# Batch 0's chain first in every engine, its softmax shift as a selection product, its rows in two halves

### Which function is being tuned?

```python
def _L0_xattn_ref(q, latent_kv, Wq, Wkv_expand, Wout):
    qp = q @ Wq.T
    kv = latent_kv @ Wkv_expand.T
    k, v = jnp.split(kv, 2, axis=-1)
    ...
    scores = jnp.einsum('bhqd,bhkd->bhqk', qh, kh) * inv_sqrt_d
    scores = jnp.where(causal, scores, jnp.finfo(scores.dtype).min)
    attn = jax.nn.softmax(scores, axis=-1)
    out = jnp.einsum('bhqk,bhkd->bhqd', attn, vh)
    ...
    return out @ Wout.T

def _L0_ffn_ref(hidden_states, gate_w, w_gate, w_up, w_down, sw_gate, sw_up, sw_down):
    scores = jax.nn.softmax(x @ gate_w.T, axis=-1)
    topk_w, topk_i = jax.lax.top_k(scores, K)
    ...
    gact = jax.nn.silu(jnp.einsum('ech,ehi->eci', xg, w_gate))
    mid = gact * jnp.einsum('ech,ehi->eci', xg, w_up)
    eout = jnp.einsum('eci,eih->ech', mid, w_down) * wbuf[..., None]
    ...
    shared = jax.nn.silu(x @ sw_gate) * (x @ sw_up) @ sw_down
    return (y + shared).reshape(b, s, h)

x = x + _L0_xattn_ref(_layernorm(x, axis=-1), ctx_512, L0_xattn_Wq, L0_xattn_Wkv_expand, L0_xattn_Wout)
x = x + _L0_ffn_ref(_layernorm(x, axis=-1), ...)
```

### What does the change do?

Batch 0's work is put ahead on every queue: on TensorE all of batch 3's projections move into the fill behind batch 0's second scores; on SyncE batch 0's rows are loaded in two halves of eight heads, and the expert weights of group 0 go ahead of batch 3's parts and rows; the latent and its weights go over ScalarE's queue; on GpSimd the fills of `v_ones`, `k_rows` and `zero_rows` move behind the parts of batch 2, and batch 3's parts and the transfers of zeros come after batch 0's masks. Three of the row loads copy one part to several row groups in one transfer. Batch 0's shift is not sent into `q_rows`: a second product into the same PSUM bank, with a column of a selection matrix as its stationary side, adds it. Idle products that keep TensorE busy are counted anew.

```diff
-Q_PARTS = ((0,), (0,), (0, 1), (1, 2))
-K_PARTS = ((0, 1, 2), (0, 1), (0,))
+Q_PARTS = ((0, 3, 0), (1, 2, 0), (2, 1, 0))
+K_PARTS = ((0, 3, 1), (0, 2, 1), (0, 1, 1))
...
-    ((), (), (), (), ()),
+    ((("x", 3), ("k", 3)), (("v", 3),), (("q", 3),), (), ()),
...
-KEEP_BUSY = {("k", 0): 11, ("q", 0): 3, ("x", 1): 2, ("s", 0, 0): 8, ("shift", 0): 7}
+KEEP_BUSY = {("k", 0): 9, ("q", 0): 3, ("x", 1): 2, ("s", 0, 0): 12, ("shift", 0): 7}
...
+FIRST_UNITS = (0, 1, 4, 5, 6, 7, 2, 3, 8, 9, 10, 11)
...
-    for b in range(ROW_BUFS):
-        proj(b)
-    for u in range(3 * NG):
+    steps.extend([("k", 0), ("x", 0), ("q", 0), ("k", 1), ("v", 0), ("x", 1), ("q", 1), ("v", 1),
+                  ("k", 2), ("x", 2), ("q", 2)])
+    for n, u in enumerate(FIRST_UNITS):
         steps.append(("s", 0, u))
-        if u in (1, 4, 7):
-            steps.append(({1: "x", 4: "k", 7: "v"}[u], 3))
-    steps.extend([("shift", 0), ("q", 3)])
+        if n == 4:
+            steps.append(("v", 2))
+    steps.append(("shift", 0))
...
+        shift_sent = range(1, B)
...
+            def after_shift(b):
+
+                if b in shift_sent:
+                    sp.wait_ge(shift_in[b], 16)
+                else:
+                    m_ring.wait_emptied(sp, ("shift", b))
+
             def load_rows(b):
                 if b >= ROW_BUFS:
 
                     t_ring.wait(sp, ("st", b - ROW_BUFS, NG - 1, 2))
-                rows_of(sp, "k", b)
-                if b >= 1:
-                    rows_of(sp, "q", b)
+                    after_shift(b - ROW_BUFS + 1)
+                for lo, hi in ((0, NH // 2), (NH // 2, NH)) if b == 0 else ((0, NH),):
+                    for k, d, rows, runs in (("k", k_parts_d, k_rows, K_PARTS), ("q", q_parts_d, q_rows, Q_PARTS)):
+                        sp.wait_ge(stored[k][b], 16)
+                        src = d[b].rearrange("a (d h) x -> a d (h x)", d=HD)[:, :, S * lo:S * hi]
+                        row = 0
+                        for first, n, step in runs:
+                            part = src[first:first + n] if step else src[first:first + 1].to_broadcast([n, HD, S * (hi - lo)])
+                            sp.dma_start(rows[row:row + HD * n, b % ROW_BUFS, lo:hi].rearrange("r h t -> r (h t)"),
+                                         part).then_inc(second_rows_in[k] if b == 0 and lo else rows_in[k][b], 16)
+                            row += HD * n
...
-            store_parts(3)
-            load_rows(3)
             for e in group(0):
                 load_gate_up(e)
                 load_down(e)
+            store_parts(3)
+            load_rows(3)
...
             last_parts(1)
             last_parts(2)
+            link(nc.gpsimd.memset(v_ones[:, :, :, :, HD:], 1.0))
+            constant(nc.gpsimd.memset(zero_rows[:], 0.0))
+            constant(nc.gpsimd.memset(k_rows[SPLIT_ROWS:P].rearrange("r b h t -> r (b h t)").bitcast(F32),
+                                      1.0 + 0x3F80 / 2 ** 23))
...
-                if b == 0:
+                if b == 1:
+
                     last_parts(3)
-                if b == 1:
-
                     pool.dma_start(xn2_d[T:T + CAP], zero_rows[:]).then_inc(zeros_stored, 16)
...
+            act.dma_start(lat[:, 0, :], ctx_t[0, :, 0:S]).then_inc(lat_in, 16)
+            act.dma_start(wkv[:], wkv_t).then_inc(wkv_in, 16)
...
             split(0, 1, "q")
             normalise(1)
+            split(1, 0, "k")
             stats_of(2)
+            normalise(2)
+            split(1, 1, "q")
             stats_of(3)
-            split(1, 0, "k")
-            split(1, 1, "q")
-            normalise(2)
             split(2, 0, "k")
+            normalise(3)
             split(2, 1, "q")
-            normalise(3)
-            for u in range(NS):
+            for u in FIRST_UNITS:
                 maxima(0, u)
             shift_parts(0)
-            split(3, 0, "k")
-            split(3, 1, "q")
...
-                k, q = k_rows[0:ROWS, b % ROW_BUFS], q_rows[0:ROWS, b % ROW_BUFS]
+                n = ROWS if sent else SPLIT_ROWS
+                k, q = k_rows[0:n, b % ROW_BUFS], q_rows[0:n, b % ROW_BUFS]
...
+                for j, (h, key, query, width) in enumerate(units):
+                    v = bank[:, width * j:width * j + width]
+                    last = nc.tensor.matmul(v, k[:, h, key:key + P], q[:, h, query:query + width],
+                                            start=True, stop=sent)
+                    if not sent:
+                        last = nc.tensor.matmul(v, sel_b[:, h:h + 1].to_broadcast([3 * NH, P]),
+                                                shift_t[:, b % 2, query:query + width], start=False, stop=True)
```

More of the change, by code:

```diff
@@ L76 @@
 TANH_UNITS = [job for fill in TAIL_FILL[1:3] for jobs in fill for job in jobs if job[0] == "gu"]
+FIRST_UNITS = (0, 1, 4, 5, 6, 7, 2, 3, 8, 9, 10, 11)
 def pe_order():
     steps = []
-    def proj(b):
-        steps.extend([("k", b), ("x", b), ("q", b), ("v", b)])
-    for b in range(ROW_BUFS):
-        proj(b)
-    for u in range(3 * NG):
+    steps.extend([("k", 0), ("x", 0), ("q", 0), ("k", 1), ("v", 0), ("x", 1), ("q", 1), ("v", 1),
+                  ("k", 2), ("x", 2), ("q", 2)])
+    for n, u in enumerate(FIRST_UNITS):
         steps.append(("s", 0, u))
-        if u in (1, 4, 7):
-            steps.append(({1: "x", 4: "k", 7: "v"}[u], 3))
-    steps.extend([("shift", 0), ("q", 3)])
+        if n == 4:
+            steps.append(("v", 2))
+    steps.append(("shift", 0))
     for b in range(B):
@@ L195, in build @@
         mask_b = sb("mask_b", [P, P], BF16)
+        sel_b = sb("sel_b", [3 * NH, NH], BF16)
         slot_iota = sb("slot_iota", [P, CAP, NT], BF16)
@@ L316, in build @@
         rows_in = {k: [sem(f"{k}_rows_in{b}") for b in range(B)] for k in "kq"}
-        shift_in = [sem(f"shift_in{i}") for i in range(2)]
+        shift_in = [sem(f"shift_in{b}") for b in range(B)]
+        second_rows_in = {k: sem(f"second_{k}_rows_in") for k in "kq"}
         shift_ready = sem("shift_ready")
@@ L355, in _ @@
             sp.dma_start(xs[:, 0:QT, :], x[0].rearrange("(t p) c -> p t c", p=P)).then_inc(x_in[0], 16)
-            sp.dma_start(lat[:, 0, :], ctx_t[0, :, 0:S]).then_inc(lat_in, 16)
-            sp.dma_start(wkv[:], wkv_t).then_inc(wkv_in, 16)
             sp.dma_start(wq[:], wq_t.rearrange("(c p) n -> p c n", p=P)).then_inc(wq_in, 16)
@@ L415, in _ @@
                 load_down(e)
+            store_parts(3)
+            load_rows(3)
             store_normalised(0)
             t_ring.wait(sp, ("st", 1, NG - 1, 2))
+            after_shift(2)
             for e in group(1):
@@ L421, in _ @@
             t_ring.wait(sp, ("st", 2, NG - 1, 2))
+            after_shift(3)
             for e in group(1):
@@ L467, in _ @@
             constant(nc.gpsimd.tensor_copy(mask_b[:], cst[:]))
[L468 to L472, removed]
+            c16 = cst[0:3 * NH, 0:NH]
+            link(nc.gpsimd.memset(c16, 0.0))
+            for a in range(3):
+                link(nc.gpsimd.affine_select(out=c16, in_=c16, compare_op=ALU.not_equal, fill=1.0, base=-NH * a,
+                                             pattern=[[-1, NH]], channel_multiplier=1))
+            constant(nc.gpsimd.tensor_copy(sel_b[:], c16))
             def last_parts(b):
@@ L619, in send_shift @@
                 if b >= 2:
-                    act.wait_ge(shift_in[b % 2], 16 * (b // 2))
+                    if b - 2 in shift_sent:
+                        act.wait_ge(shift_in[b - 2], 16)
+                    else:
+                        t_ring.wait(act, ("st", b - 2, NG - 1, 2))
                 m_ring.emptied(nc.scalar.activation(shift_t[:, b % 2, :], m_ring.bank(("shift", b))[0:3 * NH, 0:S], ACT.Copy),
                           ("shift", b))
+                if b not in shift_sent:
+                    return
                 m_ring.wait_emptied(act, ("shift", b))
@@ L626, in send_shift @@
                 act.dma_start(q_rows[SPLIT_ROWS:ROWS, b % ROW_BUFS],
-                              shift_t[:, b % 2, :]).then_inc(shift_in[b % 2], 16)
+                              shift_t[:, b % 2, :]).then_inc(shift_in[b], 16)
             def copy_at(b):
@@ L690, in _ @@
             std_of(1)
+            copy_k(1)
             copy_v(0)
-            copy_k(1)
             copy_x(1)
             std_of(2)
-            std_of(3)
             copy_q(1)
-            rows_of(act, "q", 0)
             copy_v(1)
             copy_k(2)
+            std_of(3)
             copy_x(2)
@@ L702, in _ @@
             copy_v(2)
-            copy_x(3)
-            copy_k(3)
-            copy_v(3)
+            load_table(ACT.Exp)
             send_shift(0)
-            load_table(ACT.Exp)
-            copy_q(3)
             filling = {"x": copy_x, "k": copy_k, "q": copy_q, "v": copy_v, "x2": copy_x2, "gu": gu_act}
@@ L929, in choose @@
                                         ALU.subtract).then_inc(z_ready, 1)
-                dve.wait_ge(consts, 7)
```

(21 more changed lines are left out.)

### Where does the old version spend its time?

One profiled execution on the slowest core, in us unless ns is written; L12 is line 12 of the kernel. 1 busy time (PEld: TensorE's weight loads), 2 busy tenths in 40 slices (PEclk: granted clock), 3 DMA queues, 4 the chain that ended last, 5 costly groups with the idle time before them and its releaser, 6 DMA issues.

```text
span 243.9 us, 3730 instructions
## 1 busy us (share of the span) xinstructions
PE 188.7 (77%) x1311; PEld 135.3 (55%) x1311; DVE 128.0 (52%) x354; ACT 76.2 (31%) x165; POOL 90.6 (37%) x119
## 2 busy tenths in 40 slices
PE   8497598814984398998998789898999999888000
PEld 2274455413653265875686558686878887665000
DVE  3937548711852089459836573686646555323000
ACT  2124211131740056237415750341123333322000
POOL 7701327031560043005302520005136888876610
PEclk9869779995999779999999999999979999999755
DMA  5317999997069931300490102894121554545456
GB/s 179 101 65 164 227 219 219 177 195 257 4 129 257 366 105 47 121 0 3 116 317 16 43 0 65 280 274 152 60 70 46 86 89 65 83 67 53 58 72 121
DMA packets 17374, 30.28 MB, mean 124 GB/s; under 512 B 2188, under 2 KB 11692, under 8 KB 16588
## 3 DMA queue, kind: packets, MB, share of 16 engines
q1 hardware_dynamic: 13248, 22.47, 34.1%
q0 software_dynamic: 3744, 6.69, 14.9%
q10 hardware_dynamic: 364, 0.89, 1.6%
HBM read 21.15 MB, written 9.83 MB: 127 GB/s over the span
## 4 chain that ended last, share of the span: by engine, by line
PE 41%; DMA 17%; DVE 16%; issue 11%; POOL 9%; ACT 2%; POOLq 0%; DVEq 0%; ACTq 0%
DMA q_rows<-shift_t 9%; PE s_ps L1335 6%; DMA out<-y_rows,tok_i 5%; PE m_ps L1351 5%; DVE top L820 4%; PE m_ps L1186 4%; PE s_ps L1210 3%; PE s_ps L1207 3%; PE o_ps L1255 3%; POOL odd_d L554 3%; DVE xn L792 3%; POOL out L554 3%; PE t_ps L1237 2%; PE m_ps L1293 2%; POOL k_parts L542 2%
## 5 line engine op out<-in xcount | busy, mean ns | idle before, releaser
L494 POOL TENSOR_SCALAR_AFFINE_SELECT probs<-probs 128x256 f32<-128x256 f32 (+1 forms) x48 | 23.3, 486 | 62.5 <-ACT probs L606 60.7
L820 DVE TENSOR_REDUCE top<-s_ps 128x2 f32<-128x512 f32 (+1 forms) x48 | 32.0, 686 | 19.5 <-PE s_ps L1210 19.2
L606 ACT ACTIVATE probs<-t_ps 128x512 f32<-128x512 f32 x48 | 27.7, 596 | 24.6 <-PE t_ps L1237 21.9
L1237 PE MATMUL t_ps<-q_rows,k_rows 99*128 99x256 bf16 x64 | 13.1, 296 | 14.5 <-DMA q_rows<-shift_t 14.2
L1335 PE MATMUL s_ps<-xn_t,sgu 128*128 128x256 f32 (+1 forms) x96 | 23.5, 385 | 0.0
L1210 PE MATMUL s_ps<-k_rows,q_rows 96*128 96x128 bf16 (+1 forms) x128 | 19.8, 263 | 0.0
L1207 PE MATMUL s_ps<-mask_b,ident_b 128*128 128x256 bf16 (+1 forms) x48 | 16.8, 349 | 2.7 <-DVE top L820 2.4
L1335 PEld LDWEIGHTS s_ps<-xn_t,sgu 128*128 128x128 f32 (+1 forms) x96 | 16.5, 181 | 3.4 <-issue 0.6
L1237 PEld LDWEIGHTS t_ps<-q_rows,k_rows 99*128 99x128 bf16 x64 | 5.3, 104 | 17.9 <-DMA q_rows<-shift_t 15.0
L1210 PEld LDWEIGHTS s_ps<-k_rows,q_rows 96*128 96x128 bf16 x128 | 12.6, 109 | 4.0 <-issue 1.9
L554 POOL DMA_INDIRECT out<-y_rows,tok_i x8 | 12.8, 1598 | 4.6 <-DMA out<-y_rows,tok_i 3.1
(11 more groups left out here) (166 smaller groups left out, 374.7 us busy)
## 6 DMA issues: line engine op xcount, KB each, us to landing
k_rows<-in_w_dn SPq DMA_DIRECT2D x12, 176.0 KB
k_parts_d<-k_parts SPq DMA_DIRECT2D x4, 384.0 KB, 7.6
q_parts_d<-q_parts SPq DMA_DIRECT2D x4, 384.0 KB, 6.2
k_rows<-k_parts_d SPq DMA_DIRECT2D x4, 384.0 KB, 4.7
q_rows<-q_parts_d SPq DMA_DIRECT2D x6, 256.0 KB, 7.8
wgu_early<-in_w_gu SPq DMA_DIRECT2D x4, 352.0 KB
q_rows<-in_w_gu SPq DMA_DIRECT2D x4, 352.0 KB
v_ones<-in_w_gu SPq DMA_DIRECT2D x4, 352.0 KB
```

Of the source, the lines that this page charges most:

```text
L494: nc.gpsimd.affine_select(out=v, in_=v, compare_op=ALU.is_ge, fill=0.0, base=0, pattern=[[0, v.shape[1]], [1, P]], channel_multiplier=-1). ...
L606: t_ring.emptied(nc.scalar.activation(probs[:, g % 2, u, :], t_ring.bank(job)[:], ACT.Exp, scale=HD ** -0.5), job)
L820: s_ring.emptied(nc.vector.tensor_reduce(dst, src, AX.X, ALU.max), job)
L1237: last = nc.tensor.matmul(bank[:, S * j:S * j + S], k[:, h, 0:P], q[:, h, :], start=True, stop=True)
```

### How long did it take before?

| | us |
| --- | --- |
| median of 3 runs | 245.2 (241.95 to 246.35) |
| the profiled execution, time | 245.63 |
| its span | 243.9 |
| PE busy | 188.7 (77%) |
| DVE busy | 128.0 (52%) |
| ACT busy | 76.2 (31%) |
| POOL busy | 90.6 (37%) |
| granted clock of PE, mean | 0.906 |

### What happened to the run time?

The kernel now needs 4.9% more time.

The changed kernel takes 256.7 us (254.55 to 259.69, 10 runs) against 245.2 us (241.95 to 246.49, 10 runs): the ratio is 1.049, with a 95% interval of 1.043 to 1.055. The ratio compares, of each kernel, only the executions of the faster of two groups into which they fall (the others show a lower granted clock), while medians and ranges are over all runs. It is slower by about 5%, where about 7% faster was forecast. The profiled execution took 256.39 us, with a span of 254.7 us.

A forecast was written before the change was run, and what follows sets the result against it. It took the kernel up to batch 1's scores as bound by latency, not by an engine. About 17 us gained, less 1 for GpSimd and 1 for transfers still met, written 245 - 17 + 1, gave 229 us, between 221 and 237.

The forecast's parts named there:

- transfers still met: Net sum: an allowance of 1 us, taken off the gain, for transfers that the kernel would still wait for.
- Its gain of about 17 us: Batch 0's transposed scores begin near 41 instead of 57.9, 17 us earlier, of which the first shift's transfer is 9.81.
- The way to a slower kernel that the forecast did name: Displaced fills delay masks by 7 us and block VectorE; second shift waits 10 us behind expert weights: 247 us, slower 0.02.
- the two terms of 1 us: Net sum: 1 us for GpSimd's fills before batch 0's first mask and 1 us for transfers the kernel still waits for.
- The first normalisation: Start of the kernel: 5.48 us beside GpSimd's fill, 0.73 for the next; moving the fill brings batch 0's queries 4.5 us earlier.
- Batch 0's second scores: Batch 0's transposed scores, needing no transfer of the first shift, were to begin near 41 us instead of 57.9.
- GpSimd's displaced fills: 7 us of fills between batch 2's last parts and its first causal mask, put at 1 us; at worst masks 7 us late.
- the 1 us allowed for it: Net sum: 1 us off the gain because GpSimd's 7 us of fills now stand before its first causal mask.
- the second wait for the shift: TensorE's 11.37 us from 72.10, to be filled by moved projections (about 5 us) and partner products (2.6 us), the rest paying for them.
- The selection products: Batch 0's scores: a partner of equal width per product, 0.11 us for sixteen wide, half for sixteen narrow, 2.6 us.

### Why was the prediction wrong?

**The main cause, which the forecast left out.** The kernel became slower (256.7 us against 245.2) because the query rows now come in transfers whose source has an outer dimension of 3 or 2 that can't be merged with the 16 rows inside it. With only these loads put back to four plain transfers the changed kernel took 227.9 us in its one run, 28.8 us less; with these transfers alone put into the kernel before it took 254.0 us beside 244.7, and 250.9 us at its fastest. While one of them drains, the 16 DMA engines are busy for 0.18 to 0.20 of their time and then for 0.11 to 0.13; 3 of 16 is 0.188 and 2 of 16 is 0.125. When the keys' loads were made unmergeable in the same way, by eight unused rows between their parts, with no part read twice within a transfer, the kernel of 227.9 us took 252.1 us (one run) and the shares were 0.19, 0.15 and 0.13. The Trainium skill says in "DMA: Bandwidth & Descriptors" (section "Why a DMA increments its semaphore by 16 and not by 1") that the number of engines of a transfer is the largest up to 16 that divides the slowest dimension, other than 1, of both sides. By that rule 48 rows from a source of 3 x 16 rows go on 3 engines and 32 rows from 2 x 16 on 2. The shares of this trace agree.

**Where the time went.** The transfers issued behind on the same queue landed late too: the store of batch 1's keys after 12.22 us, and the last load of its query rows, 16 rows issued behind the two slow ones, after 17.59 us. TensorE stopped for 12.18 us at 43 us, one unit into batch 0's second scores, because its static order asks for batch 1's first scores next. In the kernel of 227.9 us batch 1's second scores begin 29.1 us sooner than in the changed one (66.36 against 95.48). Of that, 24.0 us lie between the products of the first two shifts: 12.2 us are the wait, and 11.8 us a slower pace behind it. Another 5.1 us lie before the first shift: 1.6 us were lost before any row load was issued and are not the loads' doing, and in the rest stand two waits of TensorE for batch 0's query rows, 0.96 and 1.56 us. The slower pace is the granted clock: 0.50 from 55.3 to 84.6 us, with TensorE busy all the time.

**The step that failed.** The forecast allowed 1 us for "transfers still met" and gave batch 1's rows no landing time at all. It never asked how the new transfers are cut up, though the diff showed `to_broadcast([n, HD, ...])` in place of sixteen-row runs. Its gain of about 17 us needed the rows of batch 1 by 43 us; they came at 55. In place of 1 us the kernel had the wait of 12.18 us and the 11.8 us of slower pace behind it. The way to a slower kernel that the forecast did name, masks held back and the second shift waiting behind expert weights, is not what happened: the second shift's wait was gone. Its sum also has a slip of 1 us: 245 less 17, with the two terms of 1 us given back, is 230 and not 229.

**What was right, and what was luck.** The first normalisation took 0.74 us and not 5.48 once GpSimd's fill of 5.21 us was elsewhere. Batch 0's second scores began at 42.2 us (forecast 41), but only with the slow loads: with the loads mended they began at 37.0. GpSimd's displaced fills held nothing back in the changed kernel: it was through with its constants at 40.9 us and masked first at 43.9. With the loads mended its constants ended at 39.35 us and the first mask began at 39.43, 0.9 us after its exponential had ended (38.57), about the 1 us allowed for it, and TensorE stayed busy. With the loads mended, the second wait for the shift, 11.37 us before, is gone, and the span is 226.1 us against 243.9, a gain of 17.8 us where about 17 was summed up. The forecast thus describes the kernel with the mended loads (227.9 us against the 229 foretold), and not the one that was built. Even there the total owes something to luck: batch 0's second scores began 4 us sooner than foretold, and the term of the next paragraph was 3.9 us or more too small.

**A term that was mis-sized.** The selection products, the second product that adds batch 0's shift in the same bank, were put at 2.6 us, by 0.11 us for a product of 256 columns. In the kernel with mended loads each product of the pair takes 0.21 us, twice that, also the one that was there before; in its chain of waits (start, duration, what):

```profile
51.26 0.21 PE t_ps L1263
51.48 0.21 PE t_ps L1266
51.69 0.21 PE t_ps L1263
51.91 0.21 PE t_ps L1266
```

The weight loads (PEld) come one for each product there, 0.21 us apart (first block, start and duration). In the kernel with fast loads and the shift sent by a transfer (230.2 us), where one product of 99 rows follows another, two loads take 0.20 us together (second block):

```profile
51.41 0.09 PEld L1266 LDWEIGHTS t_ps<-shift_t,sel_b 48*128 48x128 bf16 x1
51.62 0.10 PEld L1263 LDWEIGHTS t_ps<-q_rows,k_rows 96*128 96x128 bf16 x1
```

```profile
57.31 0.20 PEld L1263 LDWEIGHTS t_ps<-q_rows,k_rows 99*128 99x128 bf16 x2
```

A load of 0.10 us and a product of 0.11 us add up to the 0.21 us, as if the load no longer ran beside the product before it; that is a reading of these rows and was not tested. The stage takes 21.5 us with the selection products and 15.0 without, so they cost 6.5 us and save a wait of 8.8 us for the transfer. Some 4.7 us of the 15.0 ran at half clock behind that wait; at full clock the products cost about 9 us, by an estimate from these figures. With fast loads both ways of bringing the shift end close together: 227.9 us in one run with the selection product, 230.2 us (229.48 to 233.09) with the transfer.

**The clock, in part open.** With the slow loads and the selection products the clock stayed at 0.50 for some 29 us of unbroken work after the wait. The kernel with padded keys has the same: 0.50 from 52.3 to 82 us behind a wait of 13.17 us, with the selection products. With the slow loads and the shift sent by a transfer, after a wait of 12.06 us, it was back at 1.00 by 57 us, 5 us after the wait, and the kernel took 251.5 us. With fast loads and the shift sent by a transfer it was back by 52 us, 5 us after a wait of 8.84 us. So the wait alone doesn't decide how long the clock stays low; that the selection products do would fit these four kernels, but is not shown, as their transfers run differently too. Against it, in the kernel with all transfers of before and the selection products, one execution fell from 1.00 to 0.50 at about 55 us with TensorE busy throughout, stayed there until 75 us though its last selection product began at 62.03, and took 239.0 us, where the fastest took 229.7. The kernel of 227.9 us has the same products at 1.00. Whether something in the selection products does this was not tried, and stays open. The Trainium skill says in "TensorE: Matmul & The Clock Gate" (section "What's actually happening") that the throttled state is the default and that activity releases it. The returns at 57 and 52 us agree; the 29 us at 0.50 with TensorE busy do not, and here the measurement decides.

### What carries over to other kernels?

Before an operand of a transfer gets another dimension (a repeated part, a padded pitch, a slice), work out whether its outer dimensions still merge, and how large the outermost that is left is: here 3 and 2 went with shares of 0.19 and 0.12, where the merged 48 and 32 rows had shares near 1. One issue less saved nothing, as the three took 1.85 us on the queue and the four plain ones 1.81, and it made a 384 KB load and what was queued behind it land late. A DMA share far under 1 while engines wait for a transfer is the sign; a full queue looks different. And when a large change has one small part that touches the form of a transfer, forecast that part by itself.

### What was not expected of the hardware?

- A load from a source of 3 x 16 rows and then one of 2 x 16 rows left the DMA engines at a share of 0.19 and then 0.12, and held up a store of 384 KB, issued behind them, which landed after 12.22 us.
- Two products into the same bank, with 96 and with 48 rows on the stationary side in turn, followed each other every 0.21 us at 256 columns; products of 99 rows in a row took 0.22 us for two.
- TensorE was busy without a gap for 29 us at a granted clock of 0.50, and in one execution fell to it while it was busy.
